# Moving the broadcasts of the second layer norm from the score buffers to the head-output buffers in a transformer layer

**Trace summary.** How to read it: one execution, slowest core, us unless ns; L and a number is a source line. 1 busy time by engine, 2 the same in 40 slices (tenths; PEclk the granted TensorE clock), 3 DMA queues, 4 the chain that set the end, 5 groups by cost and what they waited for, 6 DMA issues and landing times.

```text
span 4000.6 us, 35243 instructions; the slowest of 8 cores (3984.4 to 4000.6 us)
## 1 busy us (share of the span) xinstructions
PE 3278.3 (82%) x13321; PEld 1241.5 (31%) x13584; DVE 767.0 (19%) x1155; ACT 816.7 (20%) x973; POOL 334.7 (8%) x628
## 2 busy tenths in 40 slices
PE   0167799999577879999768879999957888799996
PEld 0012244444122334444212233444412223344442
DVE  1042211100512121100332221010042221301002
ACT  1133210000244210000234421000024553200001
POOL 0000011121000011112000001112100000011120
PEclk9977899999688989999778889999968889899997
DMA  6700234453020324454020033445402002244342
GB/s 216 204 0 11 95 128 146 142 155 124 0 84 1 105 97 145 142 152 147 12 84 1 6 100 122 147 143 154 131 0 85 1 1 69 95 144 146 132 144 93
DMA packets 128579, 390.34 MB, mean 98 GB/s; under 512 B 12320, under 2 KB 28832, under 8 KB 125344
## 3 DMA queue, kind: packets, MB, share of 16 engines
q0 software_dynamic: 96000, 285.25, 22.5%
q1 hardware_dynamic: 21856, 77.65, 6.2%
q10 hardware_dynamic: 10560, 25.17, 1.7%
HBM read 232.84 MB, written 25.17 MB: 64 GB/s over the span
## 4 chain that ended last, share of the span: by engine, by line
PE 76%; DVE 9%; DMA 5%; ACT 5%; issue 4%; DVEq 0%; another core or an unknown queue 0%; ACTq 0%; SPq 0%; POOL 0%; POOLq 0%
PE SA L159 23%; PE SB L159 21%; PE O L159 19%; PE SM L159 10%; PE KV L159 4%; DVE A L728 2%; ACT AR L500 2%; DMA B<-wo 1%; DVE AR L291 1%; DVE B L735 1%; DVE AR L409 1%; DMA wo_b<-AR 1%; DVE AR L566 1%; DVE A L735 1%; ACT rows L551 1%
## 5 line engine op out<-in xcount | busy, mean ns | idle before, releaser
L159 PE MATMUL O<-AR 128*128 128x512 bf16 x3376 | 830.2, 389 | 35.4 <-ACT AR L500 23.1
L159 PE MATMUL SA<-C,AR 128*128 128x512 bf16 x2756 | 625.7, 382 | 92.1 <-DVE A L728 66.9
L159 PE MATMUL SB<-C,AR 128*128 128x512 bf16 x2760 | 620.1, 379 | 2.9
L159 PEld LDWEIGHTS O<-AR 128*128 128x128 bf16 x3456 | 330.8, 100 | 473.1 <-issue 123.0
L159 PEld LDWEIGHTS SA<-C,AR 128*128 128x128 bf16 x2816 | 270.2, 98 | 430.7 <-issue 123.8
L159 PEld LDWEIGHTS SB<-C,AR 128*128 128x128 bf16 x2816 | 268.7, 98 | 331.6 <-issue 19.1
L159 PE MATMUL SA<-AR 128*128 128x512 bf16 x803 | 246.4, 421 | 128.2 <-DVE A L728 66.5
L159 PE MATMUL SM<-AR,onesb 128*1 128x512 bf16 x816 | 291.1, 425 | 65.7 <-DVE AR L566 60.9
L774 POOL DMA_DIRECT2D AR<-wg x176 | 93.1, 529 | 2395.3 <-PE SA L159 2097.2
L500 ACT ACTIVATE AR<-SA 128x1024 bf16<-128x1024 f32 x160 | 163.7, 1023 | 398.0 <-PE SA L159 398.0
L159 PE MATMUL SB<-AR 128*128 128x512 bf16 x806 | 227.5, 394 | 8.0 <-DMA AR<-wo_b 4.3
(11 more groups left out here) (93 smaller groups left out, 1867.8 us busy)
## 6 DMA issues: line engine op xcount, KB each, us to landing
AR<-wg POOLq DMA_DIRECT2D x176, 512.0 KB, 3.5
AR<-wu POOLq DMA_DIRECT2D x176, 512.0 KB, 3.5
AR<-wo_b SPq DMA_DIRECT2D x64, 512.0 KB, 3.3
AR<-wd POOLq DMA_DIRECT2D x64, 512.0 KB, 3.5
AR<-wd POOLq DMA_DIRECT2D x64, 384.0 KB, 3.4
AR<-wd POOLq DMA_DIRECT2D x64, 320.0 KB, 2.9
B<-wo SPq DMA_DIRECT2D x16, 1024.0 KB, 6.1
A<-x SPq DMA_DIRECT2D x8, 2048.0 KB, 19.4
```

Source lines behind the costliest of these rows:

```text
L159: t.matmul(o, l, r, start=a, stop=b),
```

**Timings so far.**

- time, median of 2 runs: 4004.35 us (4000.16 to 4008.53)
- the profiled execution, its own time: 4002.19 us
- span of its slowest core, which the profile shows: 4000.6 us
- spans of the 8 cores: 3984.4 to 4000.6 us
- mean granted TensorE clock of that core: 0.908
- PE (TensorE matmul) busy: 3278.3 us, 82%
- ACT (ScalarE) busy: 816.7 us, 20%
- DVE (VectorE) busy: 767.0 us, 19%
- POOL (GpSimd) busy: 334.7 us, 8%
- chain that ended last: PE, DVE, DMA, ACT, issue: 76%, 9%, 5%, 5%, 4%

**Reference program.**

```python
def _layernorm(x, axis=-1, eps=1e-5):
    m = jnp.mean(x, axis=axis, keepdims=True)
    v = jnp.var(x, axis=axis, keepdims=True)
    return (x - m) / jnp.sqrt(v + eps)
...
x = L0_attn_x                                     # (8, 2048, 2048) f32
c_kv = x @ W_dkv;  x_dq = x @ W_dq                # 128 wide
k_rope = _apply_rope(x @ W_kr, cos, sin)
# q, k, v of 16 heads of 128 from x_dq, c_kv, k_rope; causal softmax
score = jnp.where(causal, score, -jnp.inf)
attn = jax.nn.softmax(score / math.sqrt(d_h), axis=-1)
out = jnp.einsum('bhst,bhtd->bhsd', attn, v)
...
x = _layernorm(x + out @ W_o)
# W = (wq - 128) * scale, hidden width 5632
x = _layernorm(x + qlinear(silu(gate(x)) * up(x), wq_down, s_down))
```

**Patch.** The layer norm gets a parameter `wide`. With `wide=True` (the first layer norm) it is as before: the mean is spread into both halves of SA, the reciprocal deviation into both halves of SB, and the passes alternate between the halves. With `wide=False` (the second layer norm) each row is spread once, the mean into O0 and the reciprocal deviation into O1, and all 16 pairs of passes read these two. Accordingly the next tile's first scores no longer wait for the layer norm's passes (`tok_sc_rd`), but the first writers of O0 and O1 do (`tok_pb`).

```diff
-                          out_in_src=False, f32_stats=False):
+                          out_in_src=False, f32_stats=False, wide=True):
...
-                t_bcm = [MM(SA0, onesf[0:1, :], rows[0:1, 0:512],
-                            True, True, [t_mean] + sa_free, inc="T"),
-                         MM(SA1, onesf[0:1, :], rows[0:1, 0:512],
-                            True, True, [], inc="T")]
+                if wide:
+                    t_bcm = [MM(SA0, onesf[0:1, :], rows[0:1, 0:512],
+                                True, True, [t_mean] + sa_free, inc="T"),
+                             MM(SA1, onesf[0:1, :], rows[0:1, 0:512],
+                                True, True, [], inc="T")]
+                else:
+                    t_bcm = [MM(O0[:, :], onesf[0:1, :], rows[0:1, 0:512],
+                                True, True, [t_mean] + sa_free, inc="T")]
...
-                t_bcr = [MM(SB0, onesf[0:1, :], rows[0:1, 1024:1536],
-                            True, True, [t_rstd] + sb_free, inc="T"),
-                         MM(SB1, onesf[0:1, :], rows[0:1, 1024:1536],
-                            True, True, [], inc="T")]
+                if wide:
+                    t_bcr = [MM(SB0, onesf[0:1, :], rows[0:1, 1024:1536],
+                                True, True, [t_rstd] + sb_free, inc="T"),
+                             MM(SB1, onesf[0:1, :], rows[0:1, 1024:1536],
+                                True, True, [], inc="T")]
+                else:
+                    t_bcr = [MM(O1[:, :], onesf[0:1, :], rows[0:1, 1024:1536],
+                                True, True, [t_rstd] + sb_free, inc="T")]
...
-                    sab = SA0 if ec2 % 2 == 0 else SA1
-                    sbb = SB0 if ec2 % 2 == 0 else SB1
+                    if wide:
+                        sab = SA0 if ec2 % 2 == 0 else SA1
+                        sbb = SB0 if ec2 % 2 == 0 else SB1
+                    else:
+                        sab, sbb = O0[:, :], O1[:, :]
...
                 B, A, t_z, AR_CAT, [t_z[-1]], cast_out=False,
-                sa_free=[tok_pb["SA0"], tok_pb["SA1"]],
-                sb_free=[tok_pb["SB0"], tok_pb["SB1"]],
-                out_in_src=True, f32_stats=True)
+                sa_free=[tok_pb["O0"]], sb_free=[tok_pb["O1"]],
+                out_in_src=True, f32_stats=True, wide=False)
             tok_rows_free = rows_rd2
-            tok_sc_rd = [t_sub2, t_out[-1]]
+            tok_pb["O0"] = tok_pb["O1"] = t_out[-1]
```

**Effect.** The edit hardly moved the run time (-0.27%).

The changed kernel takes 3995.42 us (median of 21 runs) against 4007.93 us of the kernel before in the same comparison (20 runs). The ratio is 0.9973, with a 95% interval from 0.9964 to 0.9981. Of 4007.93 us that is 10.8 us less (7.6 to 14.4). The change makes the kernel faster by a quarter of a per cent.

A forecast was written before the change was run, and what follows sets the result against it. At each tile's end TensorE is nearly idle behind a chain of waits through statistics, two broadcasts and 16 pairs of VectorE passes. 11.4 + 5.1 - 1.5 = 15 us, so 4004 becomes 3989 us, range 3978 to 4001.

The forecast's parts named there:

- Broadcasts left out: At each of four tile ends, broadcasting each layer-norm row once saves 0.96 and 1.88 us, 2.8 us together, 11.4 us in all.
- Early scores: At three tile borders, the next tile's first scores and exps run under the passes; first product 1.7 us earlier, 5.1 us.
- Slow restart: After the gap at each tile border, TensorE's low-clock start lengthens by about 0.5 us, costing 1.5 us.
- The contrary case: Less idle time lowers the feed-forward clock from 0.93 to 0.92; four stretches lose 25 us, giving about 4014 us.

**Why the prediction was right, and which step of it failed.**

**The outcome and its main cause.** 3989 us was forecast from 4004, 15 us less; 10.8 us less (7.6 to 14.4) was measured. The forecast had two terms, 11.4 us from broadcasts left out and 5.1 us from attention started earlier, less 1.5 us for a slow restart. The whole gain is the first term: TensorE issues one broadcast fewer ahead of the variance and one fewer ahead of the passes. With each row of the second layer norm broadcast once instead of twice and nothing else changed, the kernel took 3994.68 us, 10 us less than before (5 to 15). With the buffers moved but the broadcasts doubled, it took 4006.37 us, a ratio of 1.0014 (0.9993 to 1.0036).

**Broadcasts left out: right, a little too large.** The forecast took half of each pair's time, 0.96 (half of 1.98 is 0.99) and 1.88 us, 2.8 us at each of four tile ends. At the second tile end, from the start of the reciprocal deviation's broadcast to the first pass it was 3.86 us (2000.80 to 2004.66) and is 2.15 (1994.68 to 1996.83), so 1.71 went. From the mean's broadcast to the variance subtraction it was 2.09 us and is 1.23, so 0.86 went. The records of one engine overlap, so leaving half of them out saves their distance in time and not half of the sum: the last one's tail stays. That makes 2.57 us, and it is what the first and third tile ends gained. The second gained 2.22 us, for a pause that is shown in the last section. The fourth gained 2.34 us: there the variance subtraction starts 4.73 us behind the mean row, against 4.50 at the others, and no run shows why. The sum is 9.7 us.

**Early scores: the step that failed.** The forecast said that the next tile's first two score pairs and their exps can run under the passes, and that the first product into O can then start where the passes end, 1.7 us earlier, at three tile borders. The scores did start 22 us early. The exps didn't: the first starts 0.65 us behind the last pass before and after, and the first product started 1.92 us behind it where it had been 1.82. The forecast followed TensorE's program order, and found there that the product into O stands behind the scores. It didn't do the same for ScalarE. Ahead of the exp, ScalarE's program has the store of the tile's output, and that waits for the last pass. The issue itself takes 0.47 us; the wait in front of it held ScalarE for 25.6 us. With the store issued from SyncE's queue in the changed kernel, the exps ran under the passes and the first product started 0.14 us behind the last pass, as the forecast had it. That is what shows the store to be the cause of the wait.

The Trainium skill, page "PSUM — Partial Sum Buffer", section "Engine vs sequencer instructions", says that the queues of ScalarE, VectorE and GpSimdE "are strict FIFO". The trace of the changed kernel agrees: the exp's scores in SA ended at 1997.69 (1997.06 + 0.63), and it started at 2020.16, behind the store.

What this start would have been worth is less clear. The changed kernel with the store on SyncE's queue took 3986.29 us, 18 us less than before (13 to 24), and the changed kernel as it is 10.8 us less (7.6 to 14.4). But with the store moved and nothing else changed, the time was already 4 us less (from 9 less to 1 more), and 10 us come from the broadcasts. So the forecast's 5.1 us for an earlier start are not shown, even with the store out of the way.

**Slow restart: not seen as a loss of its own.** The forecast took off 1.5 us for a longer stretch at the low clock. From the last pass to the first VectorE copy of the first head's tail, which scales the head's output (means over 8 cores), it took 14.61, 16.96 and 20.66 us before and 14.46, 17.68 and 20.58 us after, 0.5 us more in sum, of which 0.3 us is the later product. That is less than the spread between cores of one execution (16.04 to 18.06 us at the second border before), so these traces can't split it further.

**The contrary case: didn't happen.** The forecast feared that less idle time would cost clock in the feed-forward. In the second tile's feed-forward, on the slowest core, the granted clock is 0.93 before and after.

**Why the number was still inside the range.** Two terms were too large, one of them (5.1 us) by all of itself, and the deduction of 1.5 us was not needed in full. A range of 23 us around the sum held that. So that the time fell inside it is in part the width of the range; without the early scores and their deduction the forecast would have been 11.4 us less, nearer to the 10.8 us than its 15. The right sum was 9.7 us from the rows of the layer norm, with 0.3 us lost ahead of the first product.

**What to carry to other kernels.**

When a buffer is freed early, follow the released work through the program order of every engine that it needs, DMA issues included: one early exp behind one late store is a late exp. A store that waits for the end of a stage is better issued from a queue on which nothing behind it could run sooner: SyncE's next work, the loads into A, waited for the same passes. And when a change both moves something and leaves something out, cost the two apart: here the part that looked like a side effect, one broadcast less, was all of the gain.

**What was not expected of the hardware.**

- Changing the queue of a DMA brought the next stage forward by far more than the DMA's issue. The Trainium skill, page "DMA: Bandwidth & Descriptors", section "Issuing engines are not separate DMA queues", says that starting DMAs on several engines only saves the sequencer's time to start them. Here that time is the 0.47 us row of the store, and the first product into O started 1.78 us sooner at each border, because the wait moved with the issue. The measurement decides.
- PSUM traffic of three engines at once cost the passes nothing. With scores written to SA and SB and both exps reading them under the passes, the passes of the first tile end took 22.31 us from the start of the first to the end of the last (mean of cores 0 to 3); with the exps behind the passes they took 22.31 us too (mean of 8 cores).
- One pause of 0.46 us stands in the middle of the second tile's passes in the changed kernel, at the same instruction with the store on either queue, though the released pass had its operands. It is why that tile end gained 2.22 us and not 2.57:

```profile
2001.01 0.68 DVE L739 TENSOR_TENSOR A<-B,O 128x512 f32<-128x512 f32 x1
2002.15 0.69 DVE L746 TENSOR_TENSOR B<-A,O 128x512 f32<-128x512 f32 x1 [0.46 <-DVE A L739]
```

  The kernel that only halves the broadcasts has the same pause, so it isn't the buffers; the three kernels with doubled broadcasts don't have it on any core. What it is stays open.
- How soon TensorE is back at full speed after the pause differs from case to case. At the first border, slowest core each, the kernel before ends its last pass at 1098.88, and its score rows fall from 0.63 to 0.39 us at 1106.17, 7.3 us later; with the store alone moved the last pass ends at 1099.30 and the first row of 0.40 us is at 1103.64, 4.3 us later. Over 8 cores and three borders the granted clock was back at full speed after 3.3 to 4.9 us with the store alone moved, and after 3.3 to 7.7 us in the kernel before. That is one execution of each, and no run here shows what sets it. It is large enough to blur any effect of 1 us per border in the times.
